# A feature-recombination kernel: a head in a new order with two tiles built singly, and matmuls ordered by pass within a unit

## The chip, the cores and the metric

The kernel runs on one core of a Trainium2 chip. The metric is the device time of one execution in microseconds. Before the change the median of three runs is 905.75 us (905.11 to 907.94).

## What is computed

```python
x = r_x                                   # (512, 64)
pw = x[:, pairs[:, 0]] * x[:, pairs[:, 1]]                       # 2016 columns
tp = x[:, trips[:, 0]] * x[:, trips[:, 1]] * x[:, trips[:, 2]]   # 41664 columns
feats = jnp.concatenate([x, pw, tp], axis=1)
h = feats @ W + b                                                # W: (43744, 512), float32
mu = jnp.mean(h, axis=-1, keepdims=True)
var = jnp.var(h, axis=-1, keepdims=True)
hn = (h - mu) * jax.lax.rsqrt(var + LN_EPS) * gamma + beta
return jax.nn.relu(hn)
```

## The kernel before

A triple product x_i x_j x_k is x_i times a pair product. So the pair products are formed once, transposed: 16 tiles of 128 pairs by 512 rows of the batch (tile 16 holds the first pairs, tile 1 the last). For each i with enough pairs behind it (a group; the pairs themselves are group -1) the kernel multiplies the group's rows of W with pair tiles into PSUM, and VectorE adds the result, scaled by the column x_i, to `acc` (a drain, L845). Triples that don't fill a tile are formed in full and packed into 36 tiles (packs).

Float32 is kept by splitting each operand in a high and a low part of type fp32r: a product is three matmuls of 128x128 by 128x512, hi by hi (L899), hi by lo (L900), lo by hi (L901). ScalarE casts the high part (weights L789, pair tiles L752), VectorE subtracts for the low part (weights L818, pair tiles L811). Weights go through a ring of 8 tiles.

The work is a list of 331 units, and each engine runs through it in its own program order. A unit of kind tile or pack is one weight tile by four batch quarters (12 matmuls, 4 banks); a unit of a pair is one or two weight tiles by two quarters (6 matmuls each, 2 banks).

- Head, units 0 to 64: groups taken alone. `HEAD` gives their order: (-1, tiles 15 and 16), (-1, 13 and 14), (0, 13 to 15), (1, 13 and 14) and so on; up to unit 15 (`ALONE_END` is 16) they are groups whose upper tiles remain over, then small groups. Consecutive groups use banks 0 to 3 and 4 to 7 in turn. A group that opens banks waits on `drained` for all four.
- Pairs 0 to 12, units 65 to 294: two groups joined by a Strassen-Winograd scheme of seven products P1, P5, P2, P6, P3, P7, P4 in that order, over 2 to 6 chunks of two tiles (2, 3, 3, 4, 4, 3, 4, 5, 5, 6, 6, 6, 6 chunks). VectorE forms the weight differences T1 to T4 (L835); T2 stands ahead of P6, and with it ahead of the cast and the low half of P6's weights. Units with what remains over (E) stand ahead of P4.
- Packs, units 295 to 330, then layer norm and output.

The pair tiles: SP (the first ones with ACT's help) gathers rows of the transposed x into `left` and `right` (buffers of four tiles), GpSimd multiplies them (`multiply`, L695), forms the sums of a chunk (`sums_of`) and stores the products to `p_list` in HBM (`store`, L679), from which the packs' gathers read later. `TILE_ORDER` is 16, 15, 14, 13, 11, 12, 1, 2 and so on; f counts in that order. A pair tile becomes usable by a build: cast by ScalarE, low half by VectorE, of one tile ("T"), of two (a chunk, "K") or of a chunk's sums ("S"). `BUILD_AT` says ahead of which unit VectorE does a build; ScalarE does it `ACT_LEAD` = 2 units ahead. Before the change tiles 16 and 15 are built singly and 14 and 13 as chunk 7, due at unit 2. GpSimd waits for builds before it reuses a product buffer.

SP's queue in order: left gathers 0 and 1, bias, x, gathers 2 to 13, and then pair by pair the weight loads and what `CHUNK_TIME` (chunk 5, at pair 0) and `PACK_TIME` (four packs a pair, pairs 1 to 9) put there; each load waits for its buffers to come free. ACT's queue: weight load 0, right gathers 0 and 1, loads 1 to 3, then builds, casts and further head loads. VectorE waits at unit 2 for the bias and for all 14 counts of `scales_ready` (a memset and 13 sums of scale columns by GpSimd). A drain comes two units behind the last unit of its group.

Of the kernel before, what the change touches and what calls it, by code (L numbers as in the profile page):

```python
# [13 lines left out]
P = 128  # L14
# [57 lines left out]
def even(rows):  # L72

    whole = rows // 16 * 16
    return [(lo, hi) for lo, hi in ((0, whole), (whole, rows)) if lo < hi]
# [21 lines left out]
CHUNKS = 6  # L97
# [24 lines left out]
class Unit:  # L122
# [12 lines left out]
    bank_free: int = 0  # L135
# [39 lines left out]
HEAD[:1] = [(-1, PT - 1, PT), (-1, ALONE[-1], PT - 2)]  # L175
# [21 lines left out]
def add_unit(what, load, raw, width, **more):  # L197
# [5 lines left out]
    unit.bank_free = max(_bank_drain[b] for b in unit.banks) if unit.opens else 0  # L203
# [45 lines left out]
for _q, (_i, _k) in enumerate(JOINED):  # L249
# [16 lines left out]
    for _what in ("P1", "P5", "P2", "P6", "P3", "P7", "E", "P4"):  # L266
        if _what == "E":
            for _n in range(_extra):
                _u = add_unit("tile", _load["E"], _places[_extra - 1 - _n], 1, tiles=(2 * _c + 1 + _n,),
                              banks=(4, 5, 6, 7), opens=False)  # L270
                if _n == 0:
                    UNITS[_u].bank_free = max(_bank_drain[6:8])
                _last["E"] = _u
            continue
        for _at0, _w in widths(_c):
# [5 lines left out]
            if _what in ("P6", "P7", "P3") and _at0 == 0:  # L281
                UNITS[_u].bank_free = max(_bank_drain[b] for b in UNITS[_u].banks)
# [72 lines left out]
BUILDS = [("T", PT), ("T", PT - 1), ("K", 7)]  # L355
for _c in S_ORDER:
# [39 lines left out]
def build(nc, x, x_t, w, b, gamma, beta, out):  # L396
    ctx = ExitStack()
    with ctx:
# [171 lines left out]
        def _(sp):  # L570
# [61 lines left out]
            for f in range(2):  # L632
                for dst, src in gather_left(f):
                    sp.dma_start(dst, src).then_inc(gathered[f], 16)  # L634
            sp.dma_start(bias, b.to_broadcast([P, OUT])).then_inc(acc_in, 16)
            sp.dma_start(scale[:, :, 0:D], x.rearrange("(m p) d -> p m d", p=P)).then_inc(x_in, 16)
            for f in range(2, 2 * CHUNK_ORDER.index(5)):
                gather(f)
            for q, first in enumerate(PAIR_FIRST):
                for n in pair_loads[first]:  # L640
                    load(n)
                for c, when in CHUNK_TIME.items():
                    if when == q:
                        gather(2 * CHUNK_ORDER.index(c))
                        gather(2 * CHUNK_ORDER.index(c) + 1)
# [23 lines left out]
        def _(pool):  # L669
# [11 lines left out]
            def multiply(f):  # L681
                s = f % GATHER
                rows = P if f < PT else rows_of_pack(f - PT)
                if f >= PRODS:
                    pool.wait_ge(p_stored[prod_slot(f)], 16 * p_stores(f - PRODS))
                    if f < PT + PRODS:
                        pool.wait_ge(a_ready, BUILT["K", CHUNK_ORDER[f // 2 - 2]] if f // 2 > 2 else BUILT["T", PT - 1])
# [24 lines left out]
            def tiles_and_sums(c):  # L712
# [3 lines left out]
                if c <= CHUNKS:  # L716
                    sums_of(c)
# [3 lines left out]
            tiles_and_sums(CHUNK_ORDER[0])  # L721
# [7 lines left out]
            for c in CHUNK_ORDER[1:CHUNK_ORDER.index(5)]:  # L729
                tiles_and_sums(c)  # L730
            for q in range(len(JOINED)):
                for c, when in CHUNK_TIME.items():
# [244 lines left out]
```

## Time and profile before

| what | us |
|---|---|
| median of three runs | 905.75 |
| the profiled execution's own time | 906.99 |
| its span, first to last instruction | 905.2 |
| TensorE busy (95% of the span) | 861.1 |
| VectorE busy (79%) | 712.0 |
| ScalarE busy (35%) | 314.0 |
| GpSimd busy (15%) | 137.1 |
| mean granted TensorE clock | 0.994 |

Busy time is the sum of the instructions' own times. Matmuls are pipelined, so one lasts about 0.39 us while the next starts 0.23 us after it; the step from start to start is what counts. The time of the execution is 1.8 us more than its span.

### The profile page before, as it was taken

How to read it: one execution, taken by the hardware profiler on the slowest of the kernel's cores; microseconds unless marked ns; L12 is line 12 of the kernel's file. 1: busy time of each engine (PE TensorE's matmuls, PEld its weight loads, DVE VectorE, ACT ScalarE, POOL GpSimd, SP SyncE). 2: the span in 40 equal slices, each digit the busy share in tenths (PEclk: the TensorE clock that was granted, in tenths of full speed). 3: DMA queues.
4: the chain of work that ended last, by engine and by line, in shares of the span. 5: the costliest groups of instructions: out<-in, count | busy, mean ns of one | idle time of the engine just before them, and what ended most of it. 6: DMA issues, size and time to landing. Idle time of an engine off the chain costs nothing.

```text
span 905.2 us, 10774 instructions
## 1 busy us (share of the span) xinstructions
PE 861.1 (95%) x3762; PEld 708.0 (78%) x3762; DVE 712.0 (79%) x807; ACT 314.0 (35%) x375; POOL 137.1 (15%) x148
## 2 busy tenths in 40 slices
PE   0799999999989999999999999999999999999996
PEld 0678788888867878778788888888888888888885
DVE  0689965457889998997979998998887888966426
ACT  1333232212333333333433333443333335445321
POOL 3524320005303022131403040200000000000000
PEclk9999999999989999999999999999999999999998
DMA  8558444117426838376464472916034072458701
GB/s 256 149 166 240 156 155 136 47 49 243 137 94 201 273 119 246 112 236 212 154 246 121 159 225 86 300 68 235 1 99 181 26 262 85 126 163 257 198 19 47
DMA packets 77207, 142.23 MB, mean 157 GB/s; under 512 B 11440, under 2 KB 11440, under 8 KB 77152
## 3 DMA queue, kind: packets, MB, share of 16 engines
q1 hardware_dynamic: 63952, 110.47, 38.9%
q10 hardware_dynamic: 9056, 17.50, 6.0%
q0 software_dynamic: 4144, 13.57, 3.9%
q8 instruction: 30, 0.49, 0.2%
q14 instruction: 25, 0.20, 0.1%
HBM read 126.88 MB, written 14.61 MB: 156 GB/s over the span
## 4 chain that ended last, share of the span: by engine, by line
PE 81%; DVE 12%; issue 4%; SPq 2%; DMA 1%; ACT 0%; POOL 0%; DVEq 0%; ACTq 0%
PE psum L899 27%; PE psum L901 27%; PE psum L900 27%; DVE w_lo L818 5%; DVE acc L845 4%; DVE w_raw L835 3%; SPq L609 1%; DMA right<-x_t 1%; DVE a_lo L811 1%; SPq L634 0%; POOL prod L695 0%; ACT w_hi L789 0%; ACT a_hi L752 0%; DVE prod L891 0%; DVE stats L880 0%
## 5 line engine op out<-in xcount | busy, mean ns | idle before, releaser
L899 PE MATMUL psum<-w_hi,a_hi 128*128 128x512 f32 x1254 | 491.4, 392 | 36.8 <-DVE w_lo L818 34.9
L900 PE MATMUL psum<-w_lo,a_hi 128*128 128x512 f32 x1254 | 489.7, 390 | 0.0
L901 PE MATMUL psum<-w_hi,a_lo 128*128 128x512 f32 x1254 | 489.4, 390 | 0.0
L789 ACT CAST w_hi<-w_raw 128x1024 fp32r<-128x1024 f32 (+2 forms) x331 | 278.1, 859 | 536.7 <-PE psum L901 248.2
L818 DVE TENSOR_TENSOR w_lo<-w_raw,w_hi 128x1024 fp32r<-128x1024 f32 (+2 forms) x331 | 339.8, 1047 | 61.6 <-ACT w_hi L789 60.0
L899 PEld LDWEIGHTS psum<-w_hi,a_hi 128*128 128x128 f32 x1254 | 236.4, 189 | 91.2 <-DVE w_lo L818 39.2
L845 DVE SCALAR_TENSOR_TENSOR acc<-psum,scale,acc 128x512 f32<-128x512 f32 x274 | 190.6, 743 | 108.9 <-PE psum L901 108.8
L901 PEld LDWEIGHTS psum<-w_hi,a_lo 128*128 128x128 f32 x1254 | 236.4, 189 | 49.7
L900 PEld LDWEIGHTS psum<-w_lo,a_hi 128*128 128x128 f32 x1254 | 236.5, 189 | 48.6
L835 DVE TENSOR_TENSOR w_raw<-w_raw 128x1024 f32<-128x1024 f32 (+1 forms) x124 | 154.4, 1245 | 0.2
L695 POOL TENSOR_TENSOR prod<-left,right 128x512 f32<-128x512 f32 (+1 forms) x52 | 79.1, 1525 | 397.6 <-DMA right<-p_list 280.2
L679 POOL DMA_DIRECT2D q_list<-prod x36 | 20.9, 580 | 10.7 <-POOL prod L695 9.2
L811 DVE TENSOR_TENSOR a_lo<-prod,a_hi 128x1024 fp32r<-128x1024 f32 (+1 forms) x9 | 11.4, 1262 | 9.0 <-ACT a_hi L752 9.0
L705 POOL TENSOR_TENSOR sums<-prod 128x256 f32<-128x256 f32 x6 | 8.7, 1455 | 42.8 <-DVE a_lo L811 42.6
L752 ACT CAST a_hi<-prod 128x1024 fp32r<-128x1024 f32 (+1 forms) x9 | 8.5, 950 | 15.4 <-POOL prod L695 15.4
L811 DVE TENSOR_TENSOR a_lo<-left,a_hi 128x1024 fp32r<-128x1024 f32 (+2 forms) x11 | 12.2, 1121 | 0.0
L752 ACT CAST a_hi<-left 128x1024 fp32r<-128x1024 f32 (+2 forms) x11 | 10.5, 967 | 0.0
L811 DVE TENSOR_TENSOR a_lo<-right,a_hi 128x1024 fp32r<-128x1024 f32 x8 | 9.8, 1219 | 0.0
L879 DVE TENSOR_TENSOR acc<-psum,acc 128x512 f32<-128x512 f32 x4 | 2.7, 687 | 8.4 <-PE psum L901 8.4
L752 ACT CAST a_hi<-sums 128x1024 fp32r<-128x1024 f32 x6 | 6.3, 1049 | 8.2 <-POOL sums L710 8.2
L679 POOL DMA_DIRECT2D p_list<-prod x16 | 9.1, 571 | 0.0
L752 ACT CAST a_hi<-right 128x1024 fp32r<-128x1024 f32 x8 | 8.4, 1046 | 0.0
(28 smaller groups left out, 49.2 us busy)
## 6 DMA issues: line engine op xcount, KB each, us to landing
w_raw<-w SPq DMA_DIRECT2D x16, 1536.0 KB, 8.9
w_raw<-w SPq DMA_DIRECT2D x12, 1024.0 KB, 6.5
w_raw<-w SPq DMA_DIRECT2D x14, 768.0 KB, 5.4
w_raw<-w SPq DMA_DIRECT2D x8, 1280.0 KB, 7.5
q_list<-prod POOLq DMA_DIRECT2D x35, 256.0 KB, 2.6
w_raw<-w ACTq DMA_DIRECT2D x10, 512.0 KB, 4.5
left<-q_list SPq DMA_DIRECT2D x9, 512.0 KB, 4.8
p_list<-prod POOLq DMA_DIRECT2D x16, 256.0 KB, 3.4
```

What stands on the lines that cost most here:

```text
L609: sp.dma_start(dst, src).then_inc(gathered[f % GATHER], 16)
L679: pool.dma_start(dst, src).then_inc(p_stored[s], 16)
L695: nc.gpsimd.tensor_tensor(prod[0:rows, prod_slot(f), :], left[0:rows, s, :], right[0:rows, s, :], ALU.mult).then_inc(prod_ready, 1)
L752: last = nc.scalar.copy(hi, src)
L789: nc.scalar.copy(w_hi[0:rows, unit.ring:unit.ring + unit.width, :], w_raw[0:rows, unit.raw:unit.raw + unit.width, :]).then_inc(hi_ready, 1)
L811: last = nc.vector.tensor_tensor(lo, src, hi.bitcast(F32), ALU.subtract)
L818: nc.vector.tensor_tensor(w_lo[0:rows, unit.ring:unit.ring + unit.width, :], w_raw[0:rows, unit.raw:unit.raw + unit.width, :], w_hi[0:rows ...
L835: nc.vector.tensor_tensor(to, first, second, ALU.subtract).then_inc(t_ready, 1)
L845: nc.vector.scalar_tensor_tensor(out=acc[:, at.m, :], in0=psum[:, at.bank, :], scalar=scale[:, at.m, at.column:at.column + 1], in1=acc[:, ...
L899: nc.tensor.matmul(psum[:, bank, :], hi, wh, start=start, stop=False, skip_group_check=True)
L900: nc.tensor.matmul(psum[:, bank, :], hi, wl, start=False, stop=False, skip_group_check=True)
L901: return nc.tensor.matmul(psum[:, bank, :], lo, wh, start=False, stop=stop, skip_group_check=True)
```

## The change

- The head's order becomes (-1, tiles 15 and 16), (0, 13 to 15), (-1, 13 and 14), (1, ...) and on as before. Tiles 14 and 13 are built singly, at units 3 and 4.
- SP gathers f = 2 ahead of bias and x; gathers of chunk 5 (f = 14, 15) follow the others directly, and its builds come at units 50 and 53 where they were at 78 and 81. ACT issues weight load 1 between the right gathers, and loads 2 and 3 only at unit 0, behind the builds of tiles 16 and 15.
- GpSimd forms products 0 to 3, then stores them, then does chunk 6 with its sums and stores, and only then the memset and the 13 sums of the scale columns. VectorE waits at unit 2 for bias, x and the memset, and for the 13 sums at the head's end.
- Packs are formed six a pair in pairs 6 to 11, where it was four a pair in pairs 1 to 9.
- `even` leaves a run of rows whole when a number from 8 to 16 divides it or when it has under 16 rows; else it splits as before. By the code's lists this makes 446 gather DMAs out of 566.
- TensorE runs the matmuls of a unit by pass first (hi by hi for all banks, then hi by lo, then lo by hi), and waits for each bank by itself ahead of its first matmul. In a pair's unit this is done for each of the one or two weight tiles. The last six packs keep their order.

```diff
--- before.py
+++ after.py
@@ -71,8 +71,10 @@
 def even(rows):
 
+    if any(rows % k == 0 for k in range(8, 17)) or rows < 16:
+        return [(0, rows)]
     whole = rows // 16 * 16
-    return [(lo, hi) for lo, hi in ((0, whole), (whole, rows)) if lo < hi]
+    return [(0, whole), (whole, rows)]
...
@@ -172,7 +174,7 @@
-HEAD[:1] = [(-1, PT - 1, PT), (-1, ALONE[-1], PT - 2)]
+HEAD[:2] = [(-1, PT - 1, PT), HEAD[1], (-1, ALONE[-1], PT - 2)]
...
@@ -200,7 +202,7 @@
-    unit.bank_free = max(_bank_drain[b] for b in unit.banks) if unit.opens else 0
+    unit.bank_free = tuple(_bank_drain[b] if unit.opens else 0 for b in unit.banks)
...
@@ -352,21 +354,20 @@
-BUILDS = [("T", PT), ("T", PT - 1), ("K", 7)]
+BUILDS = [("T", PT - n) for n in range(4)]
...
-CHUNK_TIME = {5: 0}
-PACK_TIME = {1 + n: range(4 * n, 4 * n + 4) for n in range(PACKS // 4)}
-
-
-BUILD_AT = {("T", PT): 0, ("T", PT - 1): 1, ("K", 7): 2, ("K", 6): ALONE_END - 5, ("S", 6): ALONE_END - 3,
+PACK_TIME = {6 + n: range(6 * n, 6 * n + 6) for n in range(PACKS // 6)}
+
+
+BUILD_AT = {("T", PT): 0, ("T", PT - 1): 1, ("T", PT - 2): 3, ("T", PT - 3): 4,
+            ("K", 6): ALONE_END - 5, ("S", 6): ALONE_END - 3,
             ("K", 1): ALONE_END - 1, ("S", 1): ALONE_END + 2, ("K", 2): ALONE_END + 6, ("S", 2): ALONE_END + 9,
-            ("K", 3): ALONE_END + 12, ("S", 3): ALONE_END + 15,
-            ("K", 4): ALONE_END + 24, ("S", 4): ALONE_END + 27, ("K", 5): PAIR_FIRST[1] + 3,
-            ("S", 5): PAIR_FIRST[1] + 6}
+            ("K", 3): ALONE_END + 12, ("S", 3): ALONE_END + 15, ("K", 4): ALONE_END + 24, ("S", 4): ALONE_END + 27,
+            ("K", 5): ALONE_END + 34, ("S", 5): ALONE_END + 37}
...
@@ -632,17 +633,14 @@
+            gather(2)
             sp.dma_start(bias, b.to_broadcast([P, OUT])).then_inc(acc_in, 16)
             sp.dma_start(scale[:, :, 0:D], x.rearrange("(m p) d -> p m d", p=P)).then_inc(x_in, 16)
-            for f in range(2, 2 * CHUNK_ORDER.index(5)):
+            for f in range(3, PT):
                 gather(f)
...
@@ -713,12 +711,15 @@
-            tiles_and_sums(CHUNK_ORDER[0])
+            for f in range(4):
+                multiply(f)
+            for f in range(4):
+                store(f)
+            tiles_and_sums(CHUNK_ORDER[2])
             nc.gpsimd.memset(scale[:, :, ONE:ONE + 1], 1.0).then_inc(scales_ready, 1)
...
@@ -763,20 +761,19 @@
             load_head(0)
-            for f in range(2):
-                for dst, src in gather_right(f):
-                    act.dma_start(dst, src).then_inc(gathered[f], 16)
-            head = 1
-            while not LOADS[head].after_lo:
-                load_head(head)
-                head += 1
+            for dst, src in gather_right(0):
+                act.dma_start(dst, src).then_inc(gathered[0], 16)
+            load_head(1)
+            for dst, src in gather_right(1):
+                act.dma_start(dst, src).then_inc(gathered[1], 16)
+            head = 2
...
-                while u and head < len(HEAD) and LOADS[head].after_lo < u:
+                while head < len(HEAD) and LOADS[head].after_lo <= max(u - 1, 0):
...
@@ -856,6 +853,9 @@
                 if u == 2:
                     dve.wait_ge(acc_in, 16)
+                    dve.wait_ge(x_in, 16)
+                    dve.wait_ge(scales_ready, 1)
+                if u == HEAD_END:
                     dve.wait_ge(scales_ready, 1 + len(JOINED))
...
@@ -893,12 +893,16 @@
-            def three(bank, hi, lo, ring, start, stop, rows=P):
-                wh = w_hi[0:rows, ring, :]
-                wl = w_lo[0:rows, ring, :]
-                nc.tensor.matmul(psum[:, bank, :], hi, wh, start=start, stop=False, skip_group_check=True)
-                nc.tensor.matmul(psum[:, bank, :], hi, wl, start=False, stop=False, skip_group_check=True)
-                return nc.tensor.matmul(psum[:, bank, :], lo, wh, start=False, stop=stop, skip_group_check=True)
+            def passes(work, rows=P):
+
+                last = None
+                for n in range(3):
+                    for bank, hi, lo, ring, start, stop, wait in work:
+                        if wait and n == 0:
+                            pe.wait_ge(drained, wait)
+                        last = nc.tensor.matmul(psum[:, bank, :], (hi, hi, lo)[n], (w_hi, w_lo, w_hi)[n][0:rows, ring, :],
+                                                start=start and n == 0, stop=stop and n == 2, skip_group_check=True)
+                return last
...
@@ -907,14 +911,12 @@
-                if unit.bank_free:
-                    pe.wait_ge(drained, unit.bank_free)
...
                 else:
                     s = A_SLOT[unit.what]
                     for k in range(unit.width):
                         c = unit.chunk - 1 - k
+                        work = []
                         for m in range(2):
                             bank = unit.banks[m]
+                            wait = unit.bank_free[m] if unit.bank_free[m] > free else 0
+                            free = max(free, wait)
                             cols = slice(m * P, (m + 1) * P)
-                            last = three(bank, a_hi[:, c, s, cols], a_lo[:, c, s, cols], unit.ring + k,
-                                         bank not in begun, False)
+                            work.append((bank, a_hi[:, c, s, cols], a_lo[:, c, s, cols], unit.ring + k,
+                                         bank not in begun, False, wait))
                             begun.add(bank)
+                        last = passes(work)
```

## Rows read from the trace of the kernel before

**Rows 1.** Stretches: length, busy (count) of PE PEld DVE ACT POOL, clock, DMA, GB/s

```profile
60.00:110.00 50.00, 47.59 (x205) 37.82 (x205) 48.77 (x63) 14.18 (x22) 20.97 (x24) 1.00 0.63 194
200.00:300.00 100.00, 95.58 (x406) 77.53 (x405) 88.14 (x100) 32.74 (x40) 30.00 (x25) 0.97 0.52 170
300.00:500.00 200.00, 197.36 (x867) 162.03 (x866) 182.56 (x188) 72.84 (x79) 42.53 (x40) 1.00 0.58 188
500.00:600.00 100.00, 100.00 (x443) 82.81 (x442) 91.41 (x94) 39.18 (x43) 17.12 (x16) 1.00 0.56 180
```

**Rows 2.** Timeline of TensorE in pair 10: start us, duration us, line, operands

```profile
650.18 0.39 PE L899 MATMUL psum<-w_hi,a_hi 128*128 128x512 f32 x1
...
650.40 0.39 PE L900 MATMUL psum<-w_lo,a_hi 128*128 128x512 f32 x1
...
650.63 0.39 PE L901 MATMUL psum<-w_hi,a_lo 128*128 128x512 f32 x1
...
650.86 0.39 PE L899 MATMUL psum<-w_hi,a_hi 128*128 128x512 f32 x1
```

**Rows 3.** Costliest groups: count, busy us, mean ns; idle before, releaser

```profile
L845 DVE SCALAR_TENSOR_TENSOR acc<-psum,scale,acc 128x512 f32<-128x512 f32 x274 | 190.6, 743 | 108.9 <-PE psum L901 108.8
```

**Rows 4.** Timeline, all engines, 0 to 35 us; in brackets idle, releaser

```profile
9.65 1.26 POOL L695 TENSOR_TENSOR prod<-left,right 128x512 f32<-128x512 f32 x1 [1.51 <-DMA right<-x_t]
...
10.94 0.62 ACT L752 CAST a_hi<-prod 128x512 fp32r<-128x512 f32 x1 [1.95 <-POOL prod L695]
...
12.33 2.21 SPq L609 DMA_DIRECT2D left<-x_t  x6
...
21.44 1.26 POOL L695 TENSOR_TENSOR prod<-left,right 128x512 f32<-128x512 f32 x1 [3.03 <-DMA right<-x_t]
...
24.98 1.04 ACT L752 CAST a_hi<-prod 128x1024 fp32r<-128x1024 f32 x1 [13.42 <-POOL prod L695]
...
26.58 0.69 DVE L818 TENSOR_TENSOR w_lo<-w_raw,w_hi 128x512 fp32r<-128x512 f32 x1 [16.85 <-ACT w_hi L789]
...
27.32 0.80 PE L899 MATMUL psum<-w_hi,a_hi 128*128 128x512 f32 x1 [27.32 <-DVE w_lo L818]
...
34.09 0.74 POOL L708 TENSOR_TENSOR sums<-sums,prod 128x256 f32<-128x256 f32 x1
```

**Rows 5.** A stretch while the first gathers land, columns as in rows 1

```profile
10.00:20.00 10.00, 0.00 (x0) 0.00 (x0) 0.00 (x0) 0.62 (x1) 4.25 (x17) 1.00 1.03 327
```

**Rows 6.** DMA issues, of the page: number, KB each, median us to landing

```profile
p_list<-prod POOLq DMA_DIRECT2D x16, 256.0 KB, 3.4
```

**Rows 7.** TensorE's timeline in pair 1, with the 14 steps after 252.84

```profile
248.83 0.39 PE L901 MATMUL psum<-w_hi,a_lo 128*128 128x512 f32 x1
252.84 0.79 PE L899 MATMUL psum<-w_hi,a_hi 128*128 128x512 f32 x1 [3.62 <-DVE w_lo L818]
253.43 0.63 PE L900 MATMUL psum<-w_lo,a_hi 128*128 128x512 f32 x1
253.86 0.63 PE L901 MATMUL psum<-w_hi,a_lo 128*128 128x512 f32 x1
...
258.95 0.39 PE L901 MATMUL psum<-w_hi,a_lo 128*128 128x512 f32 x1
```

**Rows 8.** Timeline of pair 3, ahead of the first unit of P6

```profile
317.92 2.31 DVE L818 TENSOR_TENSOR w_lo<-w_raw,w_hi 128x1024 fp32r<-128x1024 f32 x1
...
324.97 0.50 PE L899 MATMUL psum<-w_hi,a_hi 128*128 128x512 f32 x1 [0.91 <-DVE w_lo L818]
```

**Rows 9.** Timeline of pairs 9 and 10: P6's first low half and matmul

```profile
593.50 1.21 DVE L818 TENSOR_TENSOR w_lo<-w_raw,w_hi 128x1024 fp32r<-128x1024 f32 x1
...
595.78 0.39 PE L899 MATMUL psum<-w_hi,a_hi 128*128 128x512 f32 x1
...
648.53 1.22 DVE L818 TENSOR_TENSOR w_lo<-w_raw,w_hi 128x1024 fp32r<-128x1024 f32 x1
...
652.90 0.39 PE L899 MATMUL psum<-w_hi,a_hi 128*128 128x512 f32 x1
```

More of the change, by code:

```diff
@@ L134 @@
     ring_free: int = 0
-    bank_free: int = 0
+    bank_free: tuple = ()
 @dataclass
@@ L271 @@
                 if _n == 0:
-                    UNITS[_u].bank_free = max(_bank_drain[6:8])
+                    UNITS[_u].bank_free = (0, 0, *_bank_drain[6:8])
                 _last["E"] = _u
@@ L281 @@
             if _what in ("P6", "P7", "P3") and _at0 == 0:
-                UNITS[_u].bank_free = max(_bank_drain[b] for b in UNITS[_u].banks)
+                UNITS[_u].bank_free = tuple(_bank_drain[b] for b in UNITS[_u].banks)
             _last[_what] = _u
@@ L641, in _ @@
                     load(n)
[L642 to L645, printed above, removed]
                 for n in PACK_TIME.get(q, ()):
@@ L728, in _ @@
                                         ALU.add).then_inc(scales_ready, 1)
-            for c in CHUNK_ORDER[1:CHUNK_ORDER.index(5)]:
+            for c in CHUNK_ORDER[3:]:
                 tiles_and_sums(c)
             for q in range(len(JOINED)):
-                for c, when in CHUNK_TIME.items():
-                    if when == q:
-                        tiles_and_sums(c)
                 for k in PACK_TIME.get(q, ()):
@@ L909, in _ @@
             begun = set()
-            built = 0
+            built = free = 0
             for u, unit in enumerate(UNITS[:N_UNITS - LAST]):
@@ L924, in _ @@
                         begun -= {6, 7}
+                    work = []
                     for m in range(BT):
                         bank = unit.banks[m]
-                        last = three(bank, columns(hi, m), columns(lo, m), unit.ring, bank not in begun, False)
+                        wait = unit.bank_free[m] if unit.bank_free[m] > free else 0
+                        free = max(free, wait)
+                        work.append((bank, columns(hi, m), columns(lo, m), unit.ring, bank not in begun, False, wait))
                         begun.add(bank)
+                    last = passes(work)
                 else:
@@ L932, in _ @@
                         c = unit.chunk - 1 - k
+                        work = []
                         for m in range(2):
                             bank = unit.banks[m]
+                            wait = unit.bank_free[m] if unit.bank_free[m] > free else 0
+                            free = max(free, wait)
                             cols = slice(m * P, (m + 1) * P)
-                            last = three(bank, a_hi[:, c, s, cols], a_lo[:, c, s, cols], unit.ring + k,
-                                         bank not in begun, False)
+                            work.append((bank, a_hi[:, c, s, cols], a_lo[:, c, s, cols], unit.ring + k,
+                                         bank not in begun, False, wait))
                             begun.add(bank)
+                        last = passes(work)
                 last.then_inc(w_used, 1)
@@ L948, in _ @@
                     hi, lo = pack_place(unit.pack, rows)
-                    last = three(unit.banks[m], columns(hi, m), columns(lo, m), unit.ring, False, u == N_UNITS - 1, rows)
+                    last = passes([(unit.banks[m], columns(hi, m), columns(lo, m), unit.ring, False, u == N_UNITS - 1, 0)], rows)
                 last.then_inc(all_summed[m], 1)
```

5 lines of the change are left out of this document (2 added, 3 removed).

## The prediction

> **What bounds the kernel now.** I read the table of stretches first. TensorE is full: between 500 and 600 us it starts 443 matmuls in 100 us and is never idle [rows 1]. Next I read single matmuls in the timeline: each starts 0.22 to 0.23 us after the one before, 0.68 us for a set of three, so 0.2267 us for one [rows 2]. The program has 1254 sets, 3762 matmuls, which is 852.8 us. The first matmul starts at 27.32 us [rows 4]. What is left are holes: 17 of about 222 matmuls are missing between 60 and 110 us (3.7 us with rounding), 37 of 443 between 200 and 300 (8.4 us), 17 of 884 between 300 and 500 (3.9 us), none after that [rows 1]. With 1.4 us for seven slow matmuls at the start (6 steps of 0.43 and one of 0.31) and 7.6 us of tail the sum is 27.3 + 852.8 + 1.4 + 3.7 + 12.2 + 7.6 = 905.0, and the span is 905.2. So the change can touch only the start, the holes and, if it alters how matmuls follow each other, the step of 0.2267.
>
> **The order by pass.** Nothing is added or removed: 3762 matmuls and as many weight loads before and after. Does it change the step? Before, the step into L900 and into L901 stays in one PSUM bank, and the step into L899 goes to another bank. In [rows 2] they are 0.22, 0.23 and 0.23: no difference. I therefore take 0 for the order, with bounds of -0.01 and +0.01 us on each step from the resolution of the rows; as both kinds of step read alike I don't put these bounds in the sum but keep them for a rival. The Trainium skill, page "TensorE: Matmul & The Clock Gate", section "Wait — 56ns, not 53.3ns?", gives 215.7 ns from start to start for 512 columns at the full clock. This trace reads 11 ns more, whether the bank changes or not; by the page's figure an estimate of 3762 x 0.011 = 41 us would be there to gain.
>
> The other half of this edit is that each of the four banks is waited for alone, right before its first matmul. A drain (L845) takes about 0.74 us [rows 3], and the fourth bank's first matmul now comes three steps later, so such a wait can shrink by at most 3 x 0.2267 = 0.68 us. Three waits of this kind lie in the holes between 60 and 110 us. I take 0.7 us in all, bounds 0 and 2.0.
>
> **The start.** Why does the first matmul wait until 27.32? Go back along the chain in [rows 4]. It needs the low half of the first weight tile (DVE, 26.58), this needs the high half (ACT, L789), and ACT does that only after a 128x1024 cast of the tile pair of chunk 7 (24.98), because ACT builds two units ahead and chunk 7 is due at unit 2. That cast waited 13.42 us for products 2 and 3, whereas product 1 was there at 9.65 + 1.26 and its cast at 10.94. Splitting the pair into T14 and T13, due at units 3 and 4, takes it from in front of unit 0. New start: product 1 about 10.0 (its loads are issued as before, with 768 KB of weights ahead of them), cast 11.3 to 11.9, two weight DMAs issued by ACT, 0.4 each as on SP below, to 12.7, cast of the weights to 13.3, low half to 14.0. TensorE starts at 14.1, 13.2 us earlier.
>
> That isn't what is gained, since the change adds a wait. At unit 2 VectorE used to wait for 14 semaphore counts that were there early; now it waits for the memset of the scale column, which GpSimd reaches only behind products 0 to 5, six stores and the sums of chunk 6. Queued behind this wait on VectorE are T14's low half, the low halves of units 3 and on, and all drains; TensorE waits for them. GpSimd's way there: gathers 2 and 3 are issued by SP by 8.2 and 12.8 (0.37 us for a DMA, from 2.21 for six [rows 4]; gather 2 is now ahead of bias and x, and has ten DMAs in place of twelve). In the trace product 2 came at 21.44, 9 us behind its last issue, for 1.8 MB of weights were in front and the DMA engines were full at 327 GB/s [rows 5]. Now 0.8 MB of them are in front and 1 MB comes behind T15's cast. I take products 2 and 3 done at 13.8 and 17.8. Four stores at 0.6 end at 20.1; product 4 needs store 1 landed, 3.4 us after issue [rows 6], so it starts at 21.8; products 4 and 5 are done by 24.7, the four sums (0.74 each, [rows 4]) by 27.8, stores and memset by 29.2. VectorE then makes T14's low half and unit 3's, 1.4 us: TensorE starts unit 3 at 30.6. It had run out of work at 14.1 + 1.4 + 36 x 0.2267 = 23.7. Before, unit 3 starts after 27.32 + 1.4 + 8.2 = 36.9. So 6.3 us are gained there, but an idle time of 6.9 us has a second cost: in the trace a hole of 3.8 us (248.83 to 252.84) is followed by 14 steps that take 6.11 us where 3.17 are usual [rows 7]; the steps are 0.43, the 1.2 GHz level. That is 2.9 us. Gain of the start: 6.3 - 2.9 = 3.4, bounds 0 (GpSimd 3.4 us later) and 9 (4 us earlier, no fall of the clock). From unit 9 on VectorE is the limit until about 110 us as before [rows 1]; I keep the 3.7 us of holes apart from the 0.7 above.
>
> **Products of the packed tiles moved.** Four a pair from pair 1 become six a pair from pair 6, and chunk 5 (two products, sums, two builds) goes from pair 0/1 to the head's end, where VectorE is half idle. What did they cost? A VectorE subtraction with both inputs in SBUF takes 1.22 us for 128x1024 alone (648.53, [rows 9]) and 2.31 where a GpSimd product lies over it (317.92, [rows 8]): 1.1 us for one product. All holes after 200 us but one are at the first unit of P6 of a pair, behind the chain T2 add, cast, low half; 324.97 is one [rows 8]. They are in pairs 1 to 6, with 3 or 4 chunks. The slack at this place is readable. Pair 10, no products: the low half is done at 649.75, the matmul starts at 652.90, 3.15 us of slack. Pair 9, four products: 594.71 against 595.78, 1.07 left [rows 9]. So four products eat 2.1 of 4.4 us; the rest falls into idle time of VectorE. The waits in pairs of 3 and 4 chunks are 0.5 to 1.1 us, which is under 2.1: without products I take them as gone, in pair 1 too, whose 3.8 us also had chunk 5's builds, and with it the 2.9 us of slow clock. Of the 12.2 us of holes after 200 us all go but pair 6's, which I count anew.
>
> What comes back: pair 6 (4 chunks) has six products, but its first packs need 47 DMAs, 17 us of SP, so only some four come before P6, as now: 1.2 us. Pairs 7 and 8 (5 chunks) have 0.5 to 0.6 of slack with four; one or two more at 0.5 to 1.1 each: 0.4 and 0.8. Pairs 9 to 11 (6 chunks) have 1.07 with four; two more make -1.1 to 0: 0.4 each on average, 1.1 in all. Sum 3.5, bounds 0.5 and 9. Main part: 12.2 - 3.5 = 8.7 gained, bounds 3 and 11.7.
>
> Fewer DMAs by the new split of rows (446 gather DMAs for 566, counted from the code): SP is not waited for by TensorE in the body, so 0. A run of 63 rows may use fewer engines and land later; that is in the bounds of the start.
>
> **Sum.** Start 3.4, bank waits 0.7, body 8.7: 12.8 us. The profiled execution took 906.99 (span 905.2 and 1.8 around it), so 894.2; the median of the runs is 1.2 lower, and 905.75 - 12.8 = 893.0.
>
> **The rivals.**
> (1) Six products crowd VectorE. If P6's wait in pairs 6 to 8 grows to the 3.8 us at which the clock fell in pair 1, each costs 3.8 + 2.9 = 6.7. Three of them and 1.5 us in pairs 9 to 11: 905.75 - 12.2 - 4.1 + 20.1 + 1.5 = 911.1, slower. The sign turns between two such falls (904.4) and three. For it: pair 6 has a wait already with four. Against it: a product costs at most 1.1, so two more add 1.1 to 2.2, less than the 3.8 it takes.
> (2) The new wait for GpSimd ends later, at 33 or more, by DMAs that land late: the start gains nothing, 905.75 - 8.7 - 0.7 = 896.4, and at 37 about 900.
> (3) The wait is short and the clock stays up, and the body's new waits are hidden: 905.75 - 9 - 0.7 - 10.5 = 885.6.
> (4) The change of banks does shorten the step. From rows: were it 0.22, the shorter of the two readings, throughout, 3762 x 0.0067 = 25 us more would go, 868. Against it is that the step with a change of bank reads no shorter [rows 2]. By the page named above the estimate would be 41 us, 852; the trace doesn't bear it out.
>
> **How the numbers follow.** Forecast 0.70, rival 1 0.07, rival 2 0.10, rival 3 0.10, rival 4 0.03. Range 884 to 902: it takes in the bounds of start and body (each alone) and rivals 2 and 3, and leaves out 1 and 4. 0.3% is 2.7 us, about what a measurement of this kernel tells from no change. Rival 1 is slower (0.06) or the same (0.01), late cases of rival 2 give another 0.03 for the same; faster 0.90.
>
> **What would show it.** First matmul near 14 us; a hole of some 7 us before matmul 37 with VectorE waiting for GpSimd, and steps of 0.43 behind it; 406 of 443 matmuls between 200 and 300 us become about 443; no hole in pairs 1 to 5, waits under 2 us at P6 in pairs 6 to 9; steps of 0.2267 everywhere. It is wrong if GpSimd is there far from 29 us, if P6 waits in pairs 1 to 5 without products, or if the step changes.

## The result and the profile after

The changed kernel takes 901.7 us (median of 5 runs, 901.3 to 902.5) where the kernel before takes 906.2 (5 runs, 905.1 to 908.5): a ratio of 0.9947, with a 95% interval of 0.9923 to 0.9971. By the ratio it is faster by 4.8 us, not by the forecast's 12.8. The profiled execution has a span of 900.5 us for 905.2.

Where the time went is seen best in the stretches. Of the changed kernel, columns as in [rows 1]:

```profile
20.00:30.00 10.00, 9.36 (x36) 7.27 (x34) 1.22 (x2) 2.80 (x5) 3.77 (x6) 1.00 0.98 309
30.00:40.00 10.00, 1.87 (x4) 1.49 (x5) 3.22 (x6) 0.00 (x0) 9.42 (x22) 0.64 0.47 149
40.00:60.00 20.00, 20.00 (x83) 16.38 (x82) 14.38 (x23) 6.89 (x10) 3.92 (x2) 0.92 0.56 157
60.00:110.00 50.00, 48.43 (x208) 38.39 (x207) 49.33 (x63) 14.80 (x22) 21.00 (x24) 1.00 0.62 196
...
200.00:300.00 100.00, 100.00 (x443) 82.81 (x442) 87.86 (x111) 33.41 (x41) 0.00 (x0) 1.00 0.30 105
300.00:500.00 200.00, 199.26 (x877) 164.03 (x876) 179.39 (x189) 73.36 (x80) 25.07 (x24) 1.00 0.47 155
500.00:600.00 100.00, 98.11 (x433) 80.73 (x432) 92.77 (x89) 37.81 (x41) 24.91 (x24) 1.00 0.64 204
```

Between 200 and 300 us TensorE now starts 443 matmuls where it started 406, and between 300 and 500 it starts 877 for 867; between 500 and 600 it starts 433 for 443. The holes behind 200 us (the steps from one matmul's start to the next in excess of 0.2267 us, summed, steps that exceed it by under 0.02 left out) were 11.9 us, slow steps included, and are 3.8. That is the body, and it came nearly as forecast. The start did not. TensorE's timeline of the changed kernel (equal lines in a row are put together, x4 is four matmuls; in brackets idle before and its releaser):

```profile
19.38 2.08 PE L903 MATMUL psum<-w_hi,a_hi 128*128 128x512 f32 x4 [19.38 <-DVE w_lo L815]
...
28.29 1.07 PE L903 MATMUL psum<-w_hi,a_lo 128*128 128x512 f32 x4
38.13 2.08 PE L903 MATMUL psum<-w_hi,a_hi 128*128 128x512 f32 x4 [8.77 <-DVE w_lo L815]
40.00 1.91 PE L903 MATMUL psum<-w_lo,a_hi 128*128 128x512 f32 x4
41.71 1.75 PE L903 MATMUL psum<-w_hi,a_lo 128*128 128x512 f32 x4
43.29 1.09 PE L903 MATMUL psum<-w_hi,a_hi 128*128 128x512 f32 x4
```

The first matmul starts at 19.4 us, 7.9 earlier than before [rows 4]. After 36 matmuls TensorE is idle for 8.8 us, and the next twelve take 43.29 - 38.13 = 5.16 us where twelve steps of 0.2267 take 2.72: the slow clock (0.64 granted in the stretch from 30 to 40 us, 0.92 in the next) costs 2.4 us more. Before, unit 3 started at 36.9 and ran at full speed. So the start, meant to gain, loses 3.7 us by the first pair (213.1 for 209.4 us). Why VectorE releases unit 3 so late stands in the timeline of GpSimd (POOL), ScalarE (ACT) and VectorE (DVE) of the changed kernel:

```profile
8.39 1.26 POOL L693 TENSOR_TENSOR prod<-left,right 128x512 f32<-128x512 f32 x1 [7.14 <-DMA right<-x_t]
...
15.62 2.48 POOL L693 TENSOR_TENSOR prod<-left,right 128x512 f32<-128x512 f32 x2 [5.98 <-DMA right<-x_t]
...
20.21 1.45 POOL L693 TENSOR_TENSOR prod<-left,right 128x512 f32<-128x512 f32 x1 [2.11 <-DMA right<-x_t]
...
21.61 2.33 POOL L677 DMA_DIRECT2D p_list<-prod  x4
...
22.87 0.69 DVE L815 TENSOR_TENSOR w_lo<-w_raw,w_hi 128x512 fp32r<-128x512 f32 x1 [2.34 <-ACT w_hi L786]
...
29.95 2.47 POOL L693 TENSOR_TENSOR prod<-left,right 128x512 f32<-128x512 f32 x2 [6.01 <-DMA p_list<-prod]
...
36.45 0.12 POOL L723 MEMSET scale<- 128x4 f32 x1
...
36.78 0.69 DVE L808 TENSOR_TENSOR a_lo<-prod,a_hi 128x512 fp32r<-128x512 f32 x1 [13.22 <-POOL scale L723]
37.38 0.69 DVE L815 TENSOR_TENSOR w_lo<-w_raw,w_hi 128x512 fp32r<-128x512 f32 x1
```

VectorE makes unit 2's low half at 22.87 and then waits 13.2 us for GpSimd's memset of one column, an instruction of 0.12 us. The wait is the one that the prediction named; it ends at 36.6 us, 7.4 later than I made it. Most of that lies in the four stores issued from 21.61 on. Product 4 waits until the first of them has landed, and the DMA issues of the changed kernel between 20 and 30 us show how long a landing took here (number, KB each, median us to landing):

```profile
p_list<-prod POOLq DMA_DIRECT2D x4, 256.0 KB, 7.8
```

The prediction had 3.4 us for it.

### The profile page after: what moved, and what is told of

Same layout as the page of the kernel before. It is cut to its first block, busy times and chain, and to the rows that moved or that the text cites. A ratio compares the mean times of both kernels' runs of the same rounds, so it can differ in the third digit from the quotient of the medians.

```text
span 900.5 us, 10597 instructions
## 1 busy us (share of the span) xinstructions
PE 860.6 (96%) x3762; PEld 708.0 (79%) x3762; DVE 710.8 (79%) x808; ACT 314.0 (35%) x376; POOL 130.1 (14%) x148
## 4 chain that ended last, share of the span: by engine, by line
PE 85%; DVE 8%; issue 3%; SPq 1%; POOL 1%; DMA 1%; ACT 0%; DVEq 0%; POOLq 0%
PE psum L903 85%; DVE w_lo L815 3%; DVE acc L842 3%; DVE w_raw L832 1%; SPq L610 1%; DMA right<-x_t 1%; DVE a_lo L808 1%; POOL prod L693 0%; SPq L635 0%; POOL p_list L677 0%; DVE prod L891 0%; POOL sums L703 0%; DVE stats L880 0%; DVE acc L879 0%; POOL sums L706 0%
## 5 line engine op out<-in xcount | busy, mean ns | idle before, releaser
L903 PE MATMUL psum<-w_hi,a_hi 128*128 128x512 f32 x1254 | 374.4, 392 | 32.6 <-DVE w_lo L815 32.1
L903 PE MATMUL psum<-w_lo,a_hi 128*128 128x512 f32 x1254 | 372.2, 391 | 0.0
L903 PE MATMUL psum<-w_hi,a_lo 128*128 128x512 f32 x1254 | 371.2, 390 | 0.0
L832 DVE TENSOR_TENSOR w_raw<-w_raw 128x1024 f32<-128x1024 f32 (+1 forms) x124 | 152.0, 1226 | 0.2
L693 POOL TENSOR_TENSOR prod<-left,right 128x512 f32<-128x512 f32 (+1 forms) x52 | 75.8, 1465 | 490.0 <-DMA right<-p_list 466.1
L808 DVE TENSOR_TENSOR a_lo<-prod,a_hi 128x1024 fp32r<-128x1024 f32 (+1 forms) x10 | 10.4, 1043 | 23.5 <-POOL scale L723 13.2
L808 DVE TENSOR_TENSOR a_lo<-left,a_hi 128x1024 fp32r<-128x1024 f32 (+2 forms) x11 | 12.3, 1122 | 0.0
```

The costliest lines, as they stand in the source:

```text
L693: nc.gpsimd.tensor_tensor(prod[0:rows, prod_slot(f), :], left[0:rows, s, :], right[0:rows, s, :], ALU.mult).then_inc(prod_ready, 1)
L808: last = nc.vector.tensor_tensor(lo, src, hi.bitcast(F32), ALU.subtract)
L832: nc.vector.tensor_tensor(to, first, second, ALU.subtract).then_inc(t_ready, 1)
L903: last = nc.tensor.matmul(psum[:, bank, :], (hi, hi, lo)[n], (w_hi, w_lo, w_hi)[n][0:rows, ring, :], start=start and n == 0, stop=stop and ...
```

## The experiments

Times of single runs scatter (the kernel before by up to 11 us over all runs, the others by 1 to 7). Spans and holes are those of one profiled execution, which need not be a middle one, so a difference of spans of 2 or 3 us says little by itself; where the medians say something else, both are given. "Holes" are summed as above.

**The body alone.** The kernel before, with only the packs' products and chunk 5 moved:

```diff
-CHUNK_TIME = {5: 0}
-PACK_TIME = {1 + n: range(4 * n, 4 * n + 4) for n in range(PACKS // 4)}
+CHUNK_TIME = {}
+PACK_TIME = {6 + n: range(6 * n, 6 * n + 6) for n in range(PACKS // 6)}
...
-            ("K", 4): ALONE_END + 24, ("S", 4): ALONE_END + 27, ("K", 5): PAIR_FIRST[1] + 3,
-            ("S", 5): PAIR_FIRST[1] + 6}
+            ("K", 4): ALONE_END + 24, ("S", 4): ALONE_END + 27, ("K", 5): ALONE_END + 34,
+            ("S", 5): ALONE_END + 37}
...
-            for f in range(2, 2 * CHUNK_ORDER.index(5)):
+            for f in range(2, PT):
...
-            for c in CHUNK_ORDER[1:CHUNK_ORDER.index(5)]:
+            for c in CHUNK_ORDER[1:]:
```

> The kernel before with one part of the change: six packs a pair in pairs 6 to 11, chunk 5 gathered with the other chunks and built at units 50 and 53. Head order, pass order and the split of rows are as before. Theory (the body's gain comes from this move alone): the 11.9 us of holes behind 200 us fall to about 3.8, as in the changed kernel, and the first matmul stays at 27.3; the execution takes 8.2 us less than before, about 898. Rival (the body's holes went through the order by pass and the waits bank by bank): the holes in pairs 1 to 5 stay in part, and the gain is under 4 us.

Measured: 898.6 us against 906.3 (ratio 0.9909, 0.9883 to 0.9936), span 897.3. Its stretches (of this kernel, columns as in [rows 1]):

```profile
200.00:300.00 100.00, 100.00 (x443) 82.81 (x442) 87.86 (x110) 33.48 (x41) 0.00 (x0) 1.00 0.32 113
300.00:500.00 200.00, 199.01 (x877) 163.99 (x876) 179.22 (x189) 74.53 (x80) 27.05 (x24) 1.00 0.47 153
500.00:600.00 100.00, 99.20 (x438) 81.68 (x437) 92.84 (x91) 37.26 (x40) 24.39 (x24) 1.00 0.61 200
```

Holes behind 200 us: 2.8 us for 11.9. The theory holds, and this part alone beats the whole change by 3.2 us of span: the rest of the change costs that much.

**The order by pass alone.** The kernel before with the changed matmul order and the waits bank by bank:

```diff
-                if unit.bank_free:
-                    pe.wait_ge(drained, unit.bank_free)
...
-                        last = three(bank, columns(hi, m), columns(lo, m), unit.ring, bank not in begun, False)
+                        wait = unit.bank_free[m] if unit.bank_free[m] > free else 0
+                        free = max(free, wait)
+                        work.append((bank, columns(hi, m), columns(lo, m), unit.ring, bank not in begun, False, wait))
...
+                    last = passes(work)
```

> The kernel before with the other part alone: matmuls of a unit by pass, and each bank waited for by itself. Theory (the step doesn't depend on whether the next matmul goes to another bank): mean step 0.2267 us as before, the holes at units 12, 13 and 16 shrink by up to 0.68 each, the body's holes stay; 0 to 1.5 us less than before. Rival (changing banks at each step matters): the step moves by at least 0.002 us, which is 7 us or more either way.

Measured: 906.6 against 906.3 (ratio 1.0005, 0.9981 to 1.0028), span 904.5. The mean undisturbed step is 0.2267 us in this kernel as in the kernel before, equal to 0.0001 over some 3650 steps each, though now every step changes the bank. Where TensorE is never idle it starts as many matmuls as [rows 1] shows:

```profile
500.00:600.00 100.00, 100.00 (x443) 82.81 (x442) 91.78 (x94) 39.16 (x42) 17.98 (x16) 1.00 0.56 180
```

The wait bank by bank did turn the hole of 1.6 us at unit 13 into three of 0.34, 0.43 and 0.43, but unit 22 waits 0.97 where it waited 0.39. The order is worth nothing here, with an uncertainty of 2 us.

**The packs alone put back.** The changed kernel, with `PACK_TIME` of the kernel before, chunk 5 left in the head:

```diff
-PACK_TIME = {6 + n: range(6 * n, 6 * n + 6) for n in range(PACKS // 6)}
+PACK_TIME = {1 + n: range(4 * n, 4 * n + 4) for n in range(PACKS // 4)}
```

> The changed kernel with the packs' products back at four a pair in pairs 1 to 9; chunk 5 stays in the head. Theory (a product that lies over VectorE's subtractions ahead of P6 costs 1.1 us, and pairs of 3 and 4 chunks have no slack for four of them): holes of 0.5 to 1.2 us come back at P6 of pairs 2 to 6, 4 to 6 us in all, those in pairs 7 and 8 (3.4 us) go, and pair 1 keeps under 1.5 of its 3.8 us since chunk 5's builds are elsewhere; the span is 901 to 903.5. Rival (chunk 5's move alone made the gain): pairs 1 to 6 stay without holes and the span falls to 897.

Measured: span 904.1 (908.7 against 906.9, ratio 1.0010, 0.9985 to 1.0036). That misses the theory's 901 to 903.5, and the profiled execution (905.9) is one of the shorter of ten. The holes are back at P6: 1.9, 0.8, 1.1 and 2.0 us in pairs 2 to 5, 0.6 in pair 1, 6.5 in all, none in pairs 7 and 8; pair 6 has 0.1, less than I expected. Two of them in TensorE's timeline of this kernel, pairs 1 and 2:

```profile
253.97 0.74 PE L903 MATMUL psum<-w_hi,a_hi 128*128 128x512 f32 x2 [0.36 <-DVE w_lo L815]
287.24 0.73 PE L903 MATMUL psum<-w_hi,a_hi 128*128 128x512 f32 x2 [1.40 <-DVE w_lo L815]
```

Pair 1 kept 0.5 of its 3.8 us and the clock stayed up: most of it went with chunk 5's move or another part of the change, which this run doesn't tell apart (the order by pass alone left it at 3.8). In pairs 2 to 5 it was the packs; pair 6's 1.2 us didn't come back with them.

**The memset first.** The changed kernel with one line moved:

```diff
+            nc.gpsimd.memset(scale[:, :, ONE:ONE + 1], 1.0).then_inc(scales_ready, 1)
             for f in range(4):
                 multiply(f)
             for f in range(4):
                 store(f)
             tiles_and_sums(CHUNK_ORDER[2])
-            nc.gpsimd.memset(scale[:, :, ONE:ONE + 1], 1.0).then_inc(scales_ready, 1)
```

> The changed kernel with GpSimd's memset of the scale column put ahead of its first product, so that VectorE's wait at unit 2 doesn't stand behind products 4 and 5, six stores and chunk 6's sums. Theory (this wait makes the hole before unit 3): T14's low half comes right behind unit 2's at about 23.5 us, no matmul waits before unit 3, the clock doesn't fall a second time; gone are 8.9 + 0.4 us of hole and some 3 us of slow steps, so about 12 us less than the changed kernel, near 889.5. Rival (data come no faster, the gathers and weight loads share full DMA engines): a hole of over 4 us appears at unit 3, 4 or 5 in its place, and the time stays over 895.

Measured: 892.9 against 906.3 (ratio 0.9842, 0.9812 to 0.9872), span 888.6, 11.9 under the changed kernel's. The profiled execution is the fastest of its four; by the medians it is 8.8 us less, where the theory had 12. VectorE's timeline of this kernel:

```profile
23.10 0.69 DVE L815 TENSOR_TENSOR w_lo<-w_raw,w_hi 128x512 fp32r<-128x512 f32 x1 [2.34 <-ACT w_hi L786]
23.71 0.69 DVE L808 TENSOR_TENSOR a_lo<-prod,a_hi 128x512 fp32r<-128x512 f32 x1
24.31 0.68 DVE L815 TENSOR_TENSOR w_lo<-w_raw,w_hi 128x512 fp32r<-128x512 f32 x1
```

T14's low half follows directly, unit 3 starts at 29.60 straight behind unit 2, and the clock stays up where the changed kernel has 0.64:

```profile
30.00:40.00 10.00, 10.00 (x45) 8.24 (x45) 8.88 (x10) 3.46 (x6) 9.83 (x15) 1.00 0.65 193
```

That is a stretch of this kernel, columns as in [rows 1]. Hole and slow clock (8.9 and 2.4) make 11.3 of the 11.9 us. Products 4 and 5 come as late as before (29.93), and no hole takes the place of the old one. The data were there: the wait alone made the hole.

**Stores earlier.** The changed kernel, two stores behind each two products:

```diff
-            for f in range(4):
-                multiply(f)
-            for f in range(4):
-                store(f)
+            for f in (0, 2):
+                multiply(f)
+                multiply(f + 1)
+                store(f)
+                store(f + 1)
```

> The changed kernel with the stores of products 0 and 1 put directly behind product 1, those of 2 and 3 behind product 3; the memset stays where it is. Theory (product 4 was late because it waits until store 1 has landed, 6.0 us of wait in the changed kernel): product 4 starts when its gather is there, at 22 to 24 us in place of 29.95, the memset comes at 29 to 31 in place of 36.5, the hole before unit 3 shrinks from 8.9 to 1 to 3 us; 8 to 11 us less than the changed kernel. Rival (the gathers of products 4 and 5 would have been late too, as the DMA engines are full): product 4 still starts after 27 us and less than 4 us are gained.

Measured: 899.8 us (ratio to before 0.9931, 0.9906 to 0.9955), span 897.8, 2.7 less (1.9 by the medians). GpSimd's timeline of this kernel:

```profile
25.11 1.28 POOL L693 TENSOR_TENSOR prod<-left,right 128x512 f32<-128x512 f32 x1 [3.17 <-DMA p_list<-prod]
29.34 1.27 POOL L693 TENSOR_TENSOR prod<-left,right 128x512 f32<-128x512 f32 x1 [2.95 <-DMA right<-x_t]
...
34.63 0.12 POOL L724 MEMSET scale<- 128x4 f32 x1
```

Half of each theory. Product 4 comes 4.8 us sooner, but product 5 then waits for its gather until 29.3, though SP had issued it by 20.6. Both the store's landing and the gather are late.

**Weight load 1 behind the gather.** The changed kernel with ACT's order of before:

```diff
-            load_head(1)
             for dst, src in gather_right(1):
                 act.dma_start(dst, src).then_inc(gathered[1], 16)
+            load_head(1)
```

> The changed kernel with ACT's 768 KB weight load 1 issued behind the right gather of tile 15, as the kernel before had it, in place of ahead of it. Theory (product 1 came at 15.62 us, not at 10.0, as its last gathers stood behind this load in ACT's queue): product 1 comes at 9.5 to 11, the first matmul at 14 to 15 in place of 19.4. The hole before unit 3 only grows by as much, since the memset comes no sooner: the time stays within 2 us of the changed kernel. Rival (the gathers are late because all DMA engines are full, or by the new split of rows): product 1 stays behind 13 us.

**The old split of rows.** The changed kernel with `even` as before:

```diff
-    if any(rows % k == 0 for k in range(8, 17)) or rows < 16:
-        return [(0, rows)]
     whole = rows // 16 * 16
-    return [(0, whole), (whole, rows)]
+    return [(lo, hi) for lo, hi in ((0, whole), (whole, rows)) if lo < hi]
```

> The changed kernel with the old split of rows (multiples of 16 and the rest apart, 566 gather DMAs for 446). Theory (the split matters little; it saves SP time in the gathers): the gathers of products 2 to 5 are issued some 1 to 4 us later, the memset comes 0 to 3 us later, the time is 0 to 3 us more than that of the changed kernel. Rival (runs of rows that use 9 to 14 of the 16 engines land later, which is why product 0 came at 8.39 and not at 6.9): product 0 comes before 7.2 us and the memset earlier than 36.5, so the time falls.

Measured: 903.6 (ratio to before 0.9960, 0.9936 to 0.9984) and 901.4 (0.9932, 0.9911 to 0.9954). First GpSimd's timeline with the load behind, then with the old split:

```profile
12.45 1.26 POOL L693 TENSOR_TENSOR prod<-left,right 128x512 f32<-128x512 f32 x1 [2.06 <-DMA right<-x_t]
```

```profile
6.65 1.26 POOL L691 TENSOR_TENSOR prod<-left,right 128x512 f32<-128x512 f32 x1 [5.40 <-DMA right<-x_t]
12.27 1.26 POOL L691 TENSOR_TENSOR prod<-left,right 128x512 f32<-128x512 f32 x1 [4.36 <-DMA right<-x_t]
```

Product 1 came at 15.6 us in the changed kernel. Either edit brings it to 12.3 or 12.5, and a kernel with both, further down, has it at 10.06, so the load in front and the new split delay product 1 by some 3 us each. Each is one of two causes; neither run reaches the 9.5 to 11 that the first theory gave. The new split shows at product 0 as well: 6.65 to 6.97 us in the six kernels with the old split, 7.6 to 9.1 in the eight with the new. The memset comes at 37.25 and 36.85, no sooner, so the time doesn't fall: what lies ahead of product 4 is decided elsewhere, as I expected of the first. Of the second run both had it wrong: the rival, as the memset comes no earlier, and the theory, as the time is not 0 to 3 us more.

**Memset first and load 1 behind.** Both edits above at once.

> Both edits at once: memset ahead of the products, and weight load 1 behind the right gather of tile 15. Theory: with VectorE free of the wait, an earlier product 1 does count, as far as products 2 and 3 follow: first matmul at 14 to 15 us, no hole over 2 us before unit 5, span 3 to 5 us under the 888.6 of the kernel with the memset alone. Rival (the gathers of tiles 14 and 13, not that of 15, set the pace): the same matmuls wait at units 1 to 3 and less than 1.5 us are gained.

Measured: 888.9 against 907.4 (ratio 0.9804, 0.9763 to 0.9846), span 887.4, only 1.2 under the kernel with the memset alone. But that kernel's profile was its fastest execution: by the medians it is 3.9 us less, by the ratios 3.4, with intervals that overlap. First matmul at 15.2, 4.4 us earlier, but unit 2 waits 1.8 us, and the first pair starts only 1.8 us earlier. The profiles are nearer to the rival and the medians to the theory, so which of them holds stays open. ScalarE casts tile 13 ahead of unit 2's weights, and product 3 is at 21.8.

**Products behind P6.** The same with one wait on GpSimd:

```diff
             for q in range(len(JOINED)):
+                if q in PACK_TIME:
+                    pool.wait_ge(lo_ready, 1 + min(u for u in range(PAIR_FIRST[q], N_UNITS) if UNITS[u].what == "P6"))
                 for k in PACK_TIME.get(q, ()):
```

> The same with one wait added on GpSimd: its products for the packs begin, in each of pairs 6 to 11, only when VectorE has made the low half of the pair's first P6 unit. Theory (the remaining 3 to 4 us of holes in pairs 6 to 8 come from products that lie over VectorE's subtractions ahead of P6): no hole over 0.3 us is left behind 200 us, 2.5 to 3.5 us less than the kernel without this wait. Rival (VectorE lacks the time in any part of the pair): holes appear at P3, P7 or P4 in their place and less than 1 us is gained.

Measured: 887.0 (ratio to before 0.9779, 0.9738 to 0.9820), span 884.3, 3.1 less (1.9 by the medians). Its stretches:

```profile
300.00:500.00 200.00, 200.00 (x882) 165.08 (x881) 177.57 (x189) 74.15 (x81) 25.06 (x25) 1.00 0.48 155
500.00:600.00 100.00, 100.00 (x442) 82.56 (x441) 94.78 (x91) 39.05 (x41) 24.47 (x24) 1.00 0.63 198
```

Of 3.5 us of holes behind 200 us 0.6 are left. As many products, the same pairs: what cost was their place within the pair.

**The same with the old split.** Kernel as above, `even` as before.

> The best kernel so far (memset first, weight load 1 behind the right gather of tile 15, pack products after P6's low half) with the old split of rows. Theory (the new split lands the first gathers 1.5 us later, as product 0 came at 6.65 us with the old split and at 8.3 to 9.1 with the new): product 1 at 9.7, the first matmul at 13 to 14 in place of 15.9, and 1 to 2 us less, if products 2 and 3 come no later. Rival (products 2 and 3 set the pace and need more DMAs of SP with the old split): the gain at the first matmul is lost again at units 1 to 3, 0 us.

Measured: 891.1 (ratio 0.9822, 0.9791 to 0.9853), span 889.1, 4.7 more. Both theories miss. TensorE's timeline and the stretch of this kernel:

```profile
13.74 2.08 PE L903 MATMUL psum<-w_hi,a_hi 128*128 128x512 f32 x4 [13.74 <-DVE w_lo L815]
...
25.51 0.80 PE L903 MATMUL psum<-w_hi,a_hi 128*128 128x512 f32 x1 [4.00 <-DVE w_lo L815]
```

```profile
20.00:30.00 10.00, 6.00 (x18) 4.46 (x17) 5.24 (x9) 2.70 (x5) 4.00 (x6) 0.75 0.92 268
30.00:40.00 10.00, 10.00 (x42) 8.18 (x41) 5.35 (x8) 3.33 (x5) 9.83 (x19) 0.91 0.47 155
```

The first matmul does start at 13.7, but unit 2 still waits for product 3 through ScalarE's order (4.0 us idle), and behind this hole the clock falls (0.75 and 0.91). An earlier start with no earlier product 3 made the kernel slower: 3.5 of the 4.7 us are lost by the first pair (203.7 for 200.2), the rest are holes in pairs 6 to 8 (1.8 us for 0.6).

**Casts later.** So ScalarE's order is the next limit: the casts of tiles 14 and 13 directly ahead of the weight casts of units 2 and 4, not 1 and 2.

```diff
-                for kind, n in BUILDS_BEFORE.get(u + ACT_LEAD, []) if u + ACT_LEAD < N_UNITS else []:
+                late = {2: [("T", PT - 2)], 4: [("T", PT - 3)]}
+                for kind, n in late.get(u, []) + [b for b in BUILDS_BEFORE.get(u + ACT_LEAD, []) if b not in (("T", PT - 2), ("T", PT - 3))]:
                     build_hi(kind, n)
```

> The best kernel so far (memset first, load 1 behind, pack products behind P6; new split of rows, span 884.3), with ScalarE's casts of tiles 14 and 13 put directly ahead of the weight casts of units 2 and 4, no longer of units 1 and 2. Theory (with VectorE free, the next limit is ScalarE's order: the weight casts of units 1 and 2 stand behind casts that wait for products 2 and 3): the hole of 0.5 us before unit 2 goes, unit 3 starts at 25.5 in place of 27.7 if product 3 is there by 22; 0.5 to 2 us less. Rival (VectorE's drains behind unit 3 are the limit, not the start): the start is earlier but pair 0 starts at 200 as before, 0 us.

> The same with the old split of rows, which started the first matmul at 13.7 but had a hole of 4.2 us before unit 2 and the slow clock behind it (span 889.1). Theory: that hole came from the same order of casts; without it the first 36 matmuls run from 13.7 to 23.4, no fall of the clock, unit 3 at 23.4 to 25, and the span is 880 to 883, below all others. Rival (later drains and builds wait for GpSimd and the gathers, whose issues take longer with the old split): new holes before pair 0 take the gain back and the span stays over 884.

Measured: with the new split 884.6 against 906.1 (ratio 0.9753, 0.9722 to 0.9784), span 882.4; with the old one 885.2 (0.9761, 0.9723 to 0.9798), span 883.4. With the new split the units follow without a hole:

```profile
15.15 2.08 PE L906 MATMUL psum<-w_hi,a_hi 128*128 128x512 f32 x4 [15.15 <-DVE w_lo L818]
...
24.57 1.07 PE L906 MATMUL psum<-w_hi,a_lo 128*128 128x512 f32 x4
25.47 1.07 PE L906 MATMUL psum<-w_hi,a_hi 128*128 128x512 f32 x4
```

Unit 3 starts at 25.47, as the theory had it, and 1.9 us are gained. With the old split the holes at the start are gone too, and it is ahead at the first pair (197.2 for 198.3), but 2.5 us of holes stand in pairs 6 to 8 where the new split has 0.6 (mostly at P7). The theory's range is missed by 0.4 us, since new holes do come as the rival had it, but in the body and not before pair 0. Why the old split has them there wasn't tested. Both kernels beat the one before by over 20 us and the changed one by some 17.

## Why the prediction was right and where it failed

- **What bounds the kernel**: full rate of TensorE with holes. It held; all kernels have 3762 matmuls at 0.2267 us, and all differences are holes, starts and the clock.
- **The order by pass**: 0 for the step, right (0.2267). The 0.7 us for waits bank by bank didn't show; the holes of units 12 to 28 are 3.7 us in the changed kernel and before, as a hole that shrank at one unit grew at a later one. The 215.7 ns of the Trainium skill ("TensorE: Matmul & The Clock Gate", section "Wait — 56ns, not 53.3ns?") were not reached with a change of bank at each step either: the measurement decides.
- **The body**: 8.7 forecast, 8.2 measured in the changed kernel (11.9 to 3.8), 9.2 with this part alone. The holes that came back were put at 3.5 and are 3.8, though placed otherwise: pair 8 has 2.2, pair 7 1.2, pair 6 0.3, pairs 9 to 11 none, where I had 0.8, 0.4, 1.2 and 1.1. Pair 8's hole is the collision of [rows 8] again, as the timeline of VectorE and GpSimd in the changed kernel shows, where 1.21 is VectorE's usual duration:

```profile
531.33 2.81 DVE L832 TENSOR_TENSOR w_raw<-w_raw 128x1024 f32<-128x1024 f32 x1
531.74 1.30 POOL L693 TENSOR_TENSOR prod<-left,right 128x512 f32<-128x512 f32 x1
...
533.94 1.33 POOL L693 TENSOR_TENSOR prod<-left,right 128x512 f32<-128x512 f32 x1
534.06 2.30 DVE L815 TENSOR_TENSOR w_lo<-w_raw,w_hi 128x1024 fp32r<-128x1024 f32 x1
```

- **The start: this is the step that failed.** The mechanism was right (chunk 7's cast held the first matmul; the new wait stands behind products 4 and 5; the clock falls behind the hole), the time at which the wait ends was mis-sized: "stores and memset by 29.2" was 36.6. Two terms make it. Product 3 ended at 21.7, not 17.8. And store 1 was given 3.4 us to land, a median over the whole run [rows 6]; here the four stores took 7.8, so that product 4 began at 29.95 for 21.8. From there to the memset it was 0.8 us shorter than forecast. The right figure stood in the trace of the kernel before: of its DMA issues between 10 and 13 us, in the full stretch of [rows 5], a row is

```profile
p_list<-prod POOLq DMA_DIRECT2D x2, 256.0 KB, 7.8
```

A median taken mostly from quieter stretches is no duration for the fullest one. That the full engines are what delays the landing is inferred from these stretches; no run changed the load alone. A third term was wrong too: product 1 was put at 10.0 and came at 15.6, since I took the 768 KB in front of its gathers as free and left the new split to the bounds; they delay it by 3 us each. It set the first matmul (19.4 for 14.1), but not the wait: with product 1 at 12.3 and 12.5 the memset came no sooner. The slow clock cost 2.4 us for 2.9. The head's new order and the later loads 2 and 3 were not tried alone.
- **The sum**: the start gained -3.7 in place of 3.4 + 0.7, which is 7.8 of the 8.1 us that the profiled gain (905.2 - 900.5) falls short of 12.8; the body makes the rest. Rival 2 (the wait for GpSimd ends at 33 to 37, "at 37 about 900") is what happened; it had a chance of 0.10, and the memset's end at 36.6 fits it. I gave it too little, because I bounded the wait by 3.4 us of lateness and summed single values through terms that lie in the same full stretch of the DMA engines, so that they can miss together.
- **Rival 1**: no. The longest wait at P6 was 2.0 us, and the clock stayed at 1.00 there. The argument against it leant on a fall only at 3.8 us, though, and that is too safe: another kernel's clock fell behind a hole of 2.05 us (last section). **Rival 3**: not in this kernel; without the wait it is 892.9, and with weight load 1 behind and no holes at P6 as well 887.0. **Rival 4**: no, the step didn't move.

## What to carry to other kernels

When a wait is put in front of an engine that feeds all others, list everything that its releaser does first on its own queue; a trivial instruction that unlocks much belongs at the queue's head. Durations of DMAs in a crowded stretch are read from that stretch, not from a median over the run. Work of an engine that slows another down costs only where the other has no slack: put it behind the critical step of each period, not only in the periods with more slack.

## What the runs showed of the hardware that I had not expected

- A start that was 2.2 us earlier (13.7 for 15.9 us) ended 4.7 us later in span. 3.5 of them were lost by the first pair: the hole before unit 2 grew from 0.5 us to 4.2 and the granted clock fell (0.75 and 0.91 in the two stretches of 10 us), while with 1.8 us of hole at the same place (span 887.4) it stayed at the 2.4 GHz level (1.00).
- The same hole can cost the clock or not. In pair 8 the changed kernel and the one with only weight load 1 behind the gather both have a hole of 2.05 us before the same unit. Stretches behind it, first of the changed kernel, then of the other, columns as in [rows 1]:

```profile
536.00:541.00 5.00, 4.59 (x20) 3.63 (x21) 5.00 (x6) 2.86 (x4) 2.06 (x3) 1.00 0.27 105
```

```profile
536.00:541.00 5.00, 4.92 (x15) 3.90 (x16) 4.64 (x5) 2.18 (x3) 1.75 (x2) 0.66 0.27 105
```

  The second loses 1.6 us more in this pair (3.8 of holes and slow steps for 2.2). So a price of holes read from one execution holds for that one.
- A 256 KB store to HBM took 7.8 us to land where the DMA engines' mean busy share is 0.98 (four stores, changed kernel) or 1.04 (two stores at 10.85 us, kernel before), and 3.3 and 2.9 us in the kernel before at shares of 0.67 and 0.63 (two stores each, issued from 24.89 and 35.59 on).
- Runs of rows moved whole by the new split need fewer DMAs, but the first gather landed 0.7 to 2.5 us later (product 0 at 7.6 to 9.1 us for 6.65 to 6.97), and product 1 in the kernel with only the split put back came 3.3 us sooner. That the split does it is shown by that run; that it is because fewer of the 16 engines share a run of 63 rows is argued only.
